# The driving product of a selective scan, divided between VectorE and GpSimd

## The chip, the cores and the metric

One Trainium2 chip; the kernel runs on all 8 cores at once, as one program. The metric is the device time of one execution in microseconds (us), that of the slowest core. A core has TensorE (PE), VectorE (DVE), ScalarE (ACT), GpSimd (POOL) and SyncE (SP, which issues DMAs), each with its own in-order stream of instructions; they meet only at semaphores. Tiles lie in SBUF with 128 partitions, and TensorE writes into four PSUM banks of 128 x 1024 f32, `bank0` to `bank3`.

## The reference

Two transformer-like blocks in a row: the first has attention with a decay and a gated mixture of experts, the second a selective state-space mixer and a routed mixture of experts. The change lies in the mixer's scan. Cut to what matters:

```python
def step(h, inp):                       # over the tokens t, for each channel (256) and state n (16)
    x_t, dt_t, B_t, C_t = inp
    dA = jnp.exp(dt_t[..., None] * A[None])
    dB = dt_t[..., None] * B_t[:, None, :]
    h = dA * h + dB * x_t[..., None]    # dB * x is the "driving" product
    y_t = jnp.sum(h * C_t[:, None, :], axis=-1)
    return (h, y_t)
...
y = y + D[None, None, :] * x_in
return y * jax.nn.silu(z) @ W_out
```

After it the second block's experts add a shared expert, `(sh @ sWd.T + sbd) * 0.1`, whose bias `sbd` the second part of the diff touches.

## The kernel before

Each core has one batch's 1024 tokens in channel-major tiles (channels on partitions) and returns one chunk of 256 tokens, its own. The tokens are laid so that the 768 of the other chunks (`LEAD`) come first and the own 256 (`LEAD:N`) last. The 256 inner channels are two halves `h` = 0, 1 of 128 partitions.

`selective_scan` (called by `mixer`, behind `mixer_input`) loops over the 16 states n. `t.u` holds dt times x, `t.span` the summed dt from a token to the own chunk (and plain dt for the own tokens). The state that enters the own chunk is a weighted sum over the 768 tokens ahead (a "fold"); only the own 256 tokens are scanned. For each state n:

- TensorE: `spread_b(n)` (L2314, two matmuls) copies B's row n over all partitions into `bank2` (`psB`), `spread_c(n)` (L2319) C's own 256 columns into `bank3`, `add_y(n)` (L2323) adds the weighted states of both halves into y. Its order is spread_c(n+1), spread_b(n+2), add_y(n).
- ScalarE: the exponential of half 0 (L2361) into `bank0`, `copy_c(n)` (L2355), the exponential of half 1 (L2361) into `bank1`, then `copy_b(n+1)` (L2350), which copies `psB` to the SBUF tile `t.Bs` (3 buffers).
- VectorE: fold of half 0 and of half 1 (L2385, 768 columns, with a read of the accumulator), scan of half 0 and of half 1 (L2391, 256 columns), then `drive(n+1)` (L2373): `psB` times `t.u` for half 0, all 1024 columns, into `t.g` (4 buffers).
- GpSimd: `drive(n+1)` (L2406): `t.Bs` times `t.u` for half 1, all 1024 columns; then `weighted(n)` (L2415): both halves' scanned states times C.

The waits that tie them: spread_b(n+1) waits for VectorE's drive(n) (`driven`), copy_b(n) for spread_b(n), both drives for copy_b(n) (`b_saved`), fold h1 for its exponential (`decayed`) and GpSimd's drive (`pool_driven`), the exponential for the scan of the same half one step before (`scanned`), weighted(n) for copy_c(n) and both scans, add_y(n) for weighted(n), copy_c(n) for spread_c(n). The order on each engine is written out by hand; the only DMA of this part of the kernel, the load of the experts' weights, is issued ahead of it.

In `experts`, GpSimd first scales `sbd` (L2603), then two blocks of the shared expert's activations (L2606, `shared_scaled`); ScalarE's last activation (L2598) uses the scaled `sbd` and waits for a semaphore of its own, also called `sbd`.

Of the kernel before, what the change touches and what calls it, by code (L numbers as in the profile page):

```python
# [10 lines left out]
ALU = mybir.AluOpType  # L11
# [9 lines left out]
LEAD = T - OWN  # L21
PAD = 4
B = 1
N = B * T
# [1187 lines left out]
def after(engine, sem, count):  # L1212

    if type(count) is not int:
        engine.wait_ge(sem, count)
    elif count > 0:
        engine.wait_ge(sem, count)
# [1072 lines left out]
def selective_scan(m, t):  # L2290

    nc = m.nc
    names = ("b_spread", "c_spread", "b_saved", "c_saved", "decayed", "driven", "pool_driven", "folded", "scanned", "weighted",
             "y_added", "y_gated", "summed")
    z = semaphores(m.sem, "ss_", names)
    dA = [m.bank[h] for h in range(HALVES)]
    psB = m.bank[2]
    y = m.bank[3][:, 0:HALVES * OWN]  # L2300
    psC = m.bank[3][:, SUP:SUP + OWN]
    out = m.bank[0][:, 0:OWN]
    by_half = lambda v: v.rearrange("p (h c) -> p h c", h=HALVES)
    pieces = [(a, a + SUP) for a in range(0, T, SUP)]
    GB, BB, CB, AHEAD = t.g.shape[1], t.Bs.shape[1], t.Cs.shape[1], 2
    assert HALVES * OWN == SUP

    with nc.Block() as block:
        @block.tensor
        def _(pe):  # L2310
            def spread_b(n):
                after(pe, z.driven, n)
                for a, c in pieces:
                    mm = nc.tensor.matmul(psB[:, a:c], t.sel[:, n, :], t.stack[:, a:c], start=True, stop=True)  # L2314
                mm.then_inc(z.b_spread, 1)

            def spread_c(n):
                after(pe, z.c_saved, n)
                nc.tensor.matmul(psC, t.sel[:, n + DS, :], t.stack[:, LEAD:N], start=True, stop=True).then_inc(z.c_spread, 1)  # L2319

            def add_y(n):
                pe.wait_ge(z.weighted, n + 1)
                nc.tensor.matmul(y, m.ident[:, :], t.g_read[:, n % 2, :, :].rearrange("p h t -> p (h t)"), start=False,  # L2323
                                 stop=n == DS - 1, skip_group_check=True).then_inc(z.y_added, 1)

            spread_b(0)
            spread_c(0)
            for h in range(HALVES):
                nc.tensor.matmul(y[:, h * OWN:(h + 1) * OWN], t.diag[:, h * P:(h + 1) * P], t.xs[:, h, LEAD:N], start=(h == 0),
                                 stop=False, skip_group_check=True)  # L2330
            spread_b(1)
            for n in range(DS):
                if n + 1 < DS:
                    spread_c(n + 1)
                if n + AHEAD < DS:
                    spread_b(n + AHEAD)
                add_y(n)

            for h in range(HALVES):
                pe.wait_ge(z.y_gated, 1)  # L2340
                mm = nc.tensor.matmul(out, m.l("w_out")[:, h * D:(h + 1) * D], t.yz[:, h, :], start=(h == 0),
                                      stop=(h == HALVES - 1))
            mm.then_inc(z.summed, 1)

        @block.scalar
        def _(act):
            def copy_b(n):
                act.wait_ge(z.b_spread, n + 1)
                after(act, z.pool_driven, n - BB + 1)
                nc.scalar.activation(t.Bs[:, n % BB, :], psB[:, :], ACT.Copy).then_inc(z.b_saved, 1)  # L2350

            def copy_c(n):
                act.wait_ge(z.c_spread, n + 1)
                after(act, z.weighted, n - CB + 1)
                nc.scalar.activation(t.Cs[:, n % CB, :], psC, ACT.Copy).then_inc(z.c_saved, 1)  # L2355

            copy_b(0)
            for n in range(DS):
                for h in range(HALVES):
                    after(act, z.scanned, HALVES * (n - 1) + h + 1)  # L2360
                    nc.scalar.activation(dA[h][:, :], t.span[:, h, :], ACT.Exp,  # L2361
                                         scale=t.A[:, h * DS + n:h * DS + n + 1]).then_inc(z.decayed, 1)
                    if h == 0:
                        copy_c(n)
                if n + 1 < DS:
                    copy_b(n + 1)

        @block.vector
        def _(dve):
            def drive(n):  # L2370
                dve.wait_ge(z.b_saved, n + 1)
                after(dve, z.weighted, n - GB + 1)
                nc.vector.tensor_tensor(t.g[:, n % GB, 0, :], psB[:, :], t.u[:, 0, :], ALU.mult).then_inc(z.driven, 1)  # L2373

            drive(0)
            for n in range(DS):
                for h in range(HALVES):
                    g = t.g[:, n % GB, h, 0:LEAD]
                    dve.wait_ge(z.decayed, HALVES * n + h + 1)
                    if h:  # L2380
                        dve.wait_ge(z.pool_driven, n + 1)
                    else:
                        dve.wait_ge(z.driven, n + 1)
                    at = (n % 2) * HALVES + h
                    nc.vector.tensor_tensor_reduce(g, dA[h][:, 0:LEAD], g, 1.0, 0.0, ALU.mult, ALU.add,  # L2385
                                                   t.carry[:, at:at + 1]).then_inc(z.folded, 1)
                for h in range(HALVES):
                    g = t.g[:, n % GB, h, LEAD:N]
                    at = (n % 2) * HALVES + h
                    dve.wait_ge(z.folded, HALVES * n + h + 1)  # L2390
                    nc.vector.tensor_tensor_scan(g, dA[h][:, LEAD:N], g, t.carry[:, at:at + 1], ALU.mult,  # L2391
                                                 ALU.add).then_inc(z.scanned, 1)
                if n + 1 < DS:
                    drive(n + 1)
            dve.wait_ge(z.y_added, DS)
            nc.vector.tensor_tensor(t.yz[:, :, :], by_half(y), t.sz[:, :, :], ALU.mult).then_inc(z.y_gated, 1)
            x = m.xC[:, LEAD:N]
            dve.wait_ge(z.summed, 1)
            nc.vector.scalar_tensor_tensor(out=x, in0=out, scalar=m.gated(1, 2, 0), in1=x, op0=ALU.mult, op1=ALU.add)

        @block.gpsimd
        def _(pool):
            def drive(n):
                pool.wait_ge(z.b_saved, n + 1)
                after(pool, z.weighted, n - GB + 1)
                nc.gpsimd.tensor_tensor(t.g[:, n % GB, 1, :], t.Bs[:, n % BB, :], t.u[:, 1, :], ALU.mult).then_inc(z.pool_driven, 1)  # L2406

            drive(0)
            for n in range(DS):
                if n + 1 < DS:  # L2410
                    drive(n + 1)
                pool.wait_ge(z.c_saved, n + 1)
                pool.wait_ge(z.scanned, HALVES * (n + 1))
                after(pool, z.y_added, n - 1)
                nc.gpsimd.tensor_tensor(t.g_read[:, n % 2, :, :], t.g[:, n % GB, :, LEAD:N],  # L2415
                                        t.Cs[:, n % CB, :].unsqueeze(1).broadcast_to([P, HALVES, OWN]),
                                        ALU.mult).then_inc(z.weighted, 1)
# [77 lines left out]
def expert_sums(m, tmp, norm, gating):  # L2495
# [1 line left out]


    nc = m.nc
    names = ("up", "gelu", "spread", "shared_scaled", "scaled", "used", "biased", "added", "stored", "sbd")  # L2500
    z = semaphores(m.sem, "ex_", names)
    PAIR = 2
    PER_E = FC // PAIR
# [7 lines left out]
    SHARED = 0.1  # L2511
    gelu = tmp[:, 0:GELUS * W].rearrange("p (u c) -> p u c", u=GELUS)
    scaled = tmp[:, GELUS * W:(GELUS + XB) * W].rearrange("p (u c) -> p u c", u=XB)
    yb = tmp[:, (GELUS + XB) * W:(GELUS + XB) * W + OWN]
    sbd = m.small[:, 40:41]

    up = [m.bank[i][:, SUP:SUP + W] for i in (0, 1, 3)]
# [15 lines left out]
    with nc.Block() as block:  # L2533
# [43 lines left out]
        def _(act):  # L2577
# [15 lines left out]
            gating.finish_on_scalar(act)  # L2593
            for c in range(GELUS_FIRST, STEPS):
                activate(c)
            act.wait_ge(z.sbd, 1)
            act.wait_ge(z.used, STEPS)
            nc.scalar.activation(yb, acc, ACT.Identity, bias=sbd).then_inc(z.biased, 1)  # L2598

        @block.gpsimd  # L2600
        def _(pool):
            pool.wait_ge(m.exp_loaded, 16)
            nc.gpsimd.tensor_scalar(sbd, m.l("sbd"), SHARED, None, ALU.mult).then_inc(z.sbd, 1)  # L2603
            for c in range(PER_E):
                pool.wait_ge(z.gelu, c + 1)
                nc.gpsimd.tensor_scalar(scaled[:, c % XB, :], gelu[:, c % GELUS, :], SHARED, None,  # L2606
                                        ALU.mult).then_inc(z.shared_scaled, 1)
# [75 lines left out]
```

## Time and profile before

| | us |
|---|---|
| median of 2 runs (590.67 and 592.41) | 591.54 |
| the profiled execution, its own time | 589.85 |
| its span, slowest core (core 7) | 588.0 |
| spans of all cores | 583.8 to 588.0 |
| VectorE busy over the span | 423.4 (72%) |
| ScalarE busy | 363.1 (62%) |
| GpSimd busy | 249.9 (42%) |
| TensorE busy (matmul) | 465.2 (79%) |

The rows further down come from one profiled execution, of its slowest core; times count from the span's start. A row of a group names the line, engine and operation, out<-in by the program's names, then the times. All of the mixer's SBUF tiles are cut from one tensor and have one name there, `mixer_arena`; so the line tells them apart. The profile's own time is the span and what lies around it, 1.85 us more.

### The profile page before, as it was taken

How to read it: one execution, taken by the hardware profiler on the slowest of the kernel's cores; microseconds unless marked ns; L12 is line 12 of the kernel's file. 1: busy time of each engine (PE TensorE's matmuls, PEld its weight loads, DVE VectorE, ACT ScalarE, POOL GpSimd, SP SyncE). 2: the span in 40 equal slices, each digit the busy share in tenths (PEclk: the TensorE clock that was granted, in tenths of full speed). 3: DMA queues.
4: the chain of work that ended last, by engine and by line, in shares of the span. 5: the costliest groups of instructions: out<-in, count | busy, mean ns of one | idle time of the engine just before them, and what ended most of it. 6: DMA issues, size and time to landing. Idle time of an engine off the chain costs nothing. (4 is left out here: it accounts for less than half of the span.)

```text
span 588.0 us, 9115 instructions; the slowest of 8 cores (583.8 to 588.0 us)
## 1 busy us (share of the span) xinstructions
PE 465.2 (79%) x2952; PEld 229.3 (39%) x2952; DVE 423.4 (72%) x880; ACT 363.1 (62%) x631; POOL 249.9 (42%) x453
## 2 busy tenths in 40 slices
PE   2813999999999999746799989589556377775897
PEld 2600443443443343433466653255331111111685
DVE  3589889889989985366676635566688899995432
ACT  3661788888888889655422630476377578773642
POOL 4257888777777777400000000003203378873200
PEclk9855899999999999977799999789877555555799
DMA  5046834853400000000000000000170000000000
GB/s 140 16 116 191 255 97 114 279 171 108 118 24 2 1 3 2 1 0 1 1 0 0 2 2 0 0 1 1 43 284 0 1 1 0 1 0 1 2 0 10
DMA packets 9440, 29.22 MB, mean 50 GB/s; under 512 B 2480, under 2 KB 3376, under 8 KB 9008
## 3 DMA queue, kind: packets, MB, share of 16 engines
q1 hardware_dynamic: 7804, 26.33, 14.9%
q10 hardware_dynamic: 1204, 1.77, 1.1%
q0 software_dynamic: 384, 0.53, 0.4%
q8 instruction: 24, 0.39, 0.3%
q14 instruction: 24, 0.20, 0.1%
HBM read 23.38 MB, written 5.24 MB: 49 GB/s over the span
## 5 line engine op out<-in xcount | busy, mean ns | idle before, releaser
L1165 ACT ACTIVATE attention_arena<-bank 128x512 f32<-128x512 f32 x256 | 140.8, 597 | 36.4 <-PE bank L1020 30.2
L1146 DVE CUSTOM_DVE_ANT_0 attention_arena<-bank,attention_arena 128x1024 f32<-128x1024 f32 x128 | 149.6, 1221 | 4.4 <-PE bank L1007 3.9
L932 POOL TENSOR_TENSOR attention_arena<-attention_arena 128x256 f32<-128x256 f32 x128 | 76.6, 613 | 23.7 <-DVE attention_arena L1146 22.5
L1086 PE MATMUL bank<-attention_arena 128*32 128x256 f32 x1024 | 81.6, 391 | 0.4 <-ACT attention_arena L1165 0.2
L1950 POOL TENSOR_TENSOR scaled_low<-ffn_tile,scaled_high 128x512 fp32r<-128x512 f32 x8 | 10.3, 1289 | 158.3 <-ACT scaled_high L2011 158.3
L1007 PE MATMUL bank<-attention_arena 64*128 64x512 bf16 x256 | 51.9, 403 | 21.3 <-DMA attention_arena<-k_parts 11.8
L2406 POOL TENSOR_TENSOR mixer_arena<-mixer_arena 128x1024 f32<-128x1024 f32 x16 | 37.6, 2347 | 21.1 <-ACT mixer_arena L2350 21.1
L2361 ACT ACTIVATE bank<-mixer_arena 128x1024 f32<-128x1024 f32 x32 | 35.8, 1118 | 8.3 <-DVE mixer_arena L2391 8.3
L1056 PE MATMUL bank<-attention_arena 51*128 51x256 bf16 x384 | 37.6, 274 | 2.9 <-ACT attention_arena L1165 1.3
L2323 PE MATMUL bank<-mixer_arena,ident 128*128 128x512 f32 x32 | 33.2, 1141 | 8.1 <-POOL mixer_arena L2415 8.0
L1020 PE MATMUL bank<-ident,attention_arena 128*128 128x128 f32 x256 | 39.6, 290 | 0.0
L2314 PE MATMUL bank<-mixer_arena,sel_n 96*128 96x512 bf16 x32 | 16.5, 620 | 24.7 <-DVE mixer_arena L2373 13.6
L1020 PEld LDWEIGHTS bank<-ident,attention_arena 128*128 128x128 f32 x256 | 28.2, 145 | 16.4 <-ACT attention_arena L1165 12.4
L1086 PEld LDWEIGHTS bank<-attention_arena 128*32 128x32 f32 x1024 | 20.2, 108 | 35.3 <-ACT attention_arena L1165 24.5
L2385 DVE CUSTOM_DVE_ANT_0 mixer_arena<-bank,mixer_arena 128x768 f32<-128x768 f32 x32 | 29.4, 955 | 2.5 <-POOL mixer_arena L2406 0.2
L1056 PEld LDWEIGHTS bank<-attention_arena 51*128 51x128 bf16 x384 | 11.0, 94 | 44.4 <-ACT attention_arena L1165 33.0
L1007 PEld LDWEIGHTS bank<-attention_arena 64*128 64x128 bf16 x256 | 12.5, 94 | 33.4 <-DMA attention_arena<-q_parts 12.1
L2583 ACT ACTIVATE ex_tmp<-bank,late 128x256 f32<-128x256 f32 x36 | 15.1, 470 | 14.7 <-PE bank L2539 14.4
L1106 DVE CAST attention_arena<-bank 3x512 bf16<-3x512 f32 x16 | 11.0, 689 | 18.1 <-PE bank L1030 18.1
L2618 DVE TENSOR_TENSOR ex_tmp<-ex_tmp,bank 128x512 f32<-128x512 f32 x16 | 10.3, 683 | 19.0 <-PE bank L2551 18.5
L2350 ACT ACTIVATE mixer_arena<-bank 128x1024 f32<-128x1024 f32 x16 | 16.4, 1024 | 10.8 <-PE bank L2314 10.8
L623 POOL TENSOR_SCALAR_AFFINE_SELECT sel_n<-sel_n 96x256 bf16<-96x256 bf16 x48 | 19.3, 403 | 7.4 <-POOL sel_n L623 0.5
(376 smaller groups left out, 981.0 us busy)
## 6 DMA issues: line engine op xcount, KB each, us to landing
late<-exp_w SPq DMA_DIRECT2D x1, 4694.5 KB, 17.2
attention_arena<-q_parts SPq DMA_DIRECT2D x32, 96.0 KB
ffn_tile<-ffn_w SPq DMA_DIRECT2D x1, 3072.0 KB, 15.6
attention_arena<-before_folded SPq DMA_DIRECT2D x8, 144.0 KB
attention_arena<-k_parts SPq DMA_DIRECT2D x24, 48.0 KB
att_tile<-att_w SPq DMA_DIRECT2D x1, 1037.0 KB, 8.3
attention_arena<-q_parts SPq DMA_DIRECT2D x16, 64.0 KB
attention_arena<-q_folded SPq DMA_DIRECT2D x7, 144.0 KB
```

The costliest lines, as they stand in the source:

```text
L623: step(nc.gpsimd.affine_select(out=rows, in_=rows, compare_op=ALU.not_equal, fill=1.0, base=-part * 2 * DS - first, pattern=[[-1, count], ...
L932: nc.gpsimd.tensor_tensor(own(k), own(k), t.rowmax[:, k % 32:k % 32 + 1].broadcast_to([P, 2 * P]), ALU.subtract).then_inc(z.lowered, 1)
L1007: mm = nc.tensor.matmul(score[k % 2][:, h * SUP:(h + 1) * SUP], t.q[g % 2][rows, e, u % 2, i * P:(i + 1) * P], t.k[g % 2][rows, e, u % 2, ...
L1020: mm = nc.tensor.transpose(tile[:, (2 * q + i) * P:(2 * q + i + 1) * P], own(k)[:, s * P:(s + 1) * P], m.ident[:, :])
L1056: mm = nc.tensor.matmul(tiles[tile_of(b, e) % 3][:, q * 2 * P:(q + 1) * 2 * P], t.kf[g % 2][rows, q, keys:keys + P], t.qf[rows, g % 2, q, ...
L1086: mm = nc.tensor.matmul(pv[32 * h:32 * (h + 1), :], t.vstat[g % 2][:, j, h, :], t.probsT[:, b % PROBS, h // 2, h % 2, :], start=(s == 0), ...
L1146: nc.vector.tensor_tensor_reduce(weighted(k), score[k % 2][:, :], t.decay[:, start:start + T], 1.0, NEG, ALU.mult, ALU.max, t.rowmax[:, k ...
L1165: nc.scalar.activation(t.probsT[:, b % PROBS, e].rearrange("p q t -> p (q t)"), tiles[tile_of(b, e) % 3], ACT.Exp).then_inc(z.emptied, 1)
L2323: nc.tensor.matmul(y, m.ident[:, :], t.g_read[:, n % 2, :, :].rearrange("p h t -> p (h t)"), start=False, stop=n == DS - 1, skip_group_che ...
L2361: nc.scalar.activation(dA[h][:, :], t.span[:, h, :], ACT.Exp, scale=t.A[:, h * DS + n:h * DS + n + 1]).then_inc(z.decayed, 1)
L2385: nc.vector.tensor_tensor_reduce(g, dA[h][:, 0:LEAD], g, 1.0, 0.0, ALU.mult, ALU.add, t.carry[:, at:at + 1]).then_inc(z.folded, 1)
L2406: nc.gpsimd.tensor_tensor(t.g[:, n % GB, 1, :], t.Bs[:, n % BB, :], t.u[:, 1, :], ALU.mult).then_inc(z.pool_driven, 1)
```

## The change

VectorE's `drive` covers only the 768 columns ahead. The own 256 columns of half 0 become a second product on GpSimd, right behind its `drive` of half 1, with a new semaphore `own_driven`. The scan of half 0 waits for it, and `copy_b` now waits for `own_driven` instead of `pool_driven` before it overwrites a buffer of `t.Bs`. In `experts` the semaphore `sbd` is removed; ScalarE waits for the first `shared_scaled` instead, which GpSimd issues behind the scaling of `sbd`.

```diff
-    names = ("b_spread", "c_spread", "b_saved", "c_saved", "decayed", "driven", "pool_driven", "folded", "scanned", "weighted",
+    names = ("b_spread", "c_spread", "b_saved", "c_saved", "decayed", "driven", "pool_driven", "own_driven", "folded", "scanned", "weighted",
...
             def copy_b(n):
                 act.wait_ge(z.b_spread, n + 1)
-                after(act, z.pool_driven, n - BB + 1)
+                after(act, z.own_driven, n - BB + 1)
...
             def drive(n):
                 dve.wait_ge(z.b_saved, n + 1)
                 after(dve, z.weighted, n - GB + 1)
-                nc.vector.tensor_tensor(t.g[:, n % GB, 0, :], psB[:, :], t.u[:, 0, :], ALU.mult).then_inc(z.driven, 1)
+                nc.vector.tensor_tensor(t.g[:, n % GB, 0, 0:LEAD], psB[:, 0:LEAD], t.u[:, 0, 0:LEAD],
+                                        ALU.mult).then_inc(z.driven, 1)
...
                     at = (n % 2) * HALVES + h
+                    if h == 0:
+                        dve.wait_ge(z.own_driven, n + 1)
                     dve.wait_ge(z.folded, HALVES * n + h + 1)
...
                 nc.gpsimd.tensor_tensor(t.g[:, n % GB, 1, :], t.Bs[:, n % BB, :], t.u[:, 1, :], ALU.mult).then_inc(z.pool_driven, 1)
+                nc.gpsimd.tensor_tensor(t.g[:, n % GB, 0, LEAD:N], t.Bs[:, n % BB, LEAD:N], t.u[:, 0, LEAD:N],
+                                        ALU.mult).then_inc(z.own_driven, 1)
...
-    names = ("up", "gelu", "spread", "shared_scaled", "scaled", "used", "biased", "added", "stored", "sbd")
+    names = ("up", "gelu", "spread", "shared_scaled", "scaled", "used", "biased", "added", "stored")
...
-            act.wait_ge(z.sbd, 1)
+            act.wait_ge(z.shared_scaled, 1)
             act.wait_ge(z.used, STEPS)
...
-            nc.gpsimd.tensor_scalar(sbd, m.l("sbd"), SHARED, None, ALU.mult).then_inc(z.sbd, 1)
+            nc.gpsimd.tensor_scalar(sbd, m.l("sbd"), SHARED, None, ALU.mult)
```

## Rows read from the trace of the kernel before

**Rows 1.** Table by stretches, the scan: PE, PEld, DVE, ACT, POOL busy, PEclk, DMA share, GB/s.

```profile
463.50:534.50 71.00, 50.53 (x77) 11.85 (x76) 68.39 (x112) 54.89 (x63) 55.99 (x31) 0.50 0.00 0
```

**Rows 2.** Waits, 463 to 538 us: waiter <- awaited, total us, times, longest.

```profile
POOL mixer_arena L2406 <- ACT mixer_arena L2350: 21.1, 16, 8.2
...
PE bank L2314 <- DVE mixer_arena L2373: 13.6, 15, 3.5
ACT mixer_arena L2350 <- PE bank L2314: 10.8, 15, 5.6
...
DVE mixer_arena L2385 <- POOL mixer_arena L2406: 0.2, 1, 0.2
```

**Rows 3.** Timeline, scan: start, length, engine, line, operation, count [idle before <-releaser].

```profile
466.04 0.96 DVE L2385 CUSTOM_DVE_ANT_0 mixer_arena<-bank,mixer_arena 128x768 f32<-128x768 f32 x1 [0.20 <-POOL mixer_arena L2406]
...
472.11 1.12 ACT L2361 ACTIVATE bank<-mixer_arena 128x1024 f32<-128x1024 f32 x1 [0.53 <-DVE mixer_arena L2391]
472.45 0.42 PE L2319 MATMUL bank<-mixer_arena,sel_n 96*128 96x256 bf16 x1
472.63 1.20 DVE L2373 TENSOR_TENSOR mixer_arena<-bank,mixer_arena 128x1024 f32<-128x1024 f32 x1
473.16 0.37 ACT L2355 ACTIVATE mixer_arena<-bank 128x256 f32<-128x256 f32 x1
...
473.96 1.27 POOL L2415 TENSOR_TENSOR mixer_arena<-mixer_arena 128x512 f32<-128x512 f32 x1
...
475.28 2.08 PE L2323 MATMUL bank<-mixer_arena,ident 128*128 128x512 f32 x2 [0.36 <-POOL mixer_arena L2415]
...
475.73 1.39 DVE L2391 TENSOR_TENSOR_SCAN mixer_arena<-bank,mixer_arena 128x256 f32<-128x256 f32 x2
476.06 2.35 POOL L2406 TENSOR_TENSOR mixer_arena<-mixer_arena 128x1024 f32<-128x1024 f32 x1 [0.83 <-ACT mixer_arena L2350]
...
476.51 1.12 ACT L2361 ACTIVATE bank<-mixer_arena 128x1024 f32<-128x1024 f32 x1 [0.53 <-DVE mixer_arena L2391]
477.04 1.20 DVE L2373 TENSOR_TENSOR mixer_arena<-bank,mixer_arena 128x1024 f32<-128x1024 f32 x1
477.15 0.42 PE L2319 MATMUL bank<-mixer_arena,sel_n 96*128 96x256 bf16 x1
477.61 0.38 ACT L2355 ACTIVATE mixer_arena<-bank 128x256 f32<-128x256 f32 x1
477.88 1.11 ACT L2361 ACTIVATE bank<-mixer_arena 128x1024 f32<-128x1024 f32 x1
...
478.36 1.27 POOL L2415 TENSOR_TENSOR mixer_arena<-mixer_arena 128x512 f32<-128x512 f32 x1
...
479.26 0.95 DVE L2385 CUSTOM_DVE_ANT_0 mixer_arena<-bank,mixer_arena 128x768 f32<-128x768 f32 x1
479.36 1.02 ACT L2350 ACTIVATE mixer_arena<-bank 128x1024 f32<-128x1024 f32 x1 [0.36 <-PE bank L2314]
...
480.46 2.35 POOL L2406 TENSOR_TENSOR mixer_arena<-mixer_arena 128x1024 f32<-128x1024 f32 x1 [0.83 <-ACT mixer_arena L2350]
```

**Rows 4.** Single lines: count, ns min/median/max, first and last start, form.

```profile
L2373 DVE TENSOR_TENSOR mixer_arena<-bank,mixer_arena x16: 1195/1198/1224, 463.5 to 529.9; 128x1024 f32<-128x1024 f32 x16
...
L2406 POOL TENSOR_TENSOR mixer_arena<-mixer_arena x16: 2344/2347/2350, 463.5 to 528.9; 128x1024 f32<-128x1024 f32 x16
...
L2415 POOL TENSOR_TENSOR mixer_arena<-mixer_arena x16: 1262/1270/1277, 469.3 to 534.5; 128x512 f32<-128x512 f32 x16
...
L932 POOL TENSOR_TENSOR attention_arena<-attention_arena x128: 610/613/616, 51.6 to 225.0; 128x256 f32<-128x256 f32 x128
...
L2618 DVE TENSOR_TENSOR ex_tmp<-ex_tmp,bank x16: 678/683/689, 556.7 to 581.9; 128x512 f32<-128x512 f32 x16
```

**Rows 5.** Single lines of the experts stage, columns as in rows 4.

```profile
L2606 POOL TENSOR_SCALAR ex_tmp<-ex_tmp x2: 1501/1511/1521, 550.8 to 552.5; 128x512 f32<-128x512 f32 x2
...
L2598 ACT ACTIVATE ex_tmp<-bank,small x1: 475/475/475, 584.9 to 584.9; 128x256 f32<-128x256 f32 x1
```

## The prediction

> **What bounds the kernel now.** I read the page first: VectorE is the busiest engine after TensorE over the whole span, but the change touches one stage, so the share that counts is that stage's. The table by stretches for 463.5 to 534.5 us [rows 1] shows the scan: 71.0 us, VectorE busy 68.39 us (96%), GpSimd 55.99 (79%), ScalarE 54.89, TensorE 50.53 with a granted clock of 0.50, which is the 1.2 GHz level. Taken alone, this says "VectorE is the bound, take work off it".
>
> The list of waits for the stage [rows 2] says who follows whom. GpSimd waits for the copy of B (L2350) in each of 16 steps, that copy waits for TensorE's spread of B (L2314) in 15, and the spread waits for VectorE's drive (L2373) in 15. VectorE itself waited for GpSimd once, 0.2 us (at 466.04, in the first step [rows 3]), and for nothing after that. The drive starts at 472.63 and 477.04 [rows 3], and 16 drives lie between 463.5 and 529.9 [rows 4], so a step is 4.41 us of VectorE work back to back.
>
> The third view is the timeline of one and a half steps [rows 3], read for what would be late next. There is a second ring, which takes two steps. Numbering steps from 0, it runs: weighted(1) on GpSimd starts at 473.96; add_y(1) on TensorE 475.28; TensorE works in order, so spread_c(3) starts only at 477.15, behind it; copy_c(3) on ScalarE 477.61; ScalarE works in order too, so its second exponential of step 3 starts at 477.88, and copy_b(4) comes behind that; drive(4) on GpSimd follows, and weighted(3) stands behind drive(4) in GpSimd's order.
>
> Its links, all from starts in [rows 3]: weighted to add_y 1.32; add_y to spread_c 1.87; spread_c to copy_c 0.46; copy_c to exponential 0.27; exponential to copy_b at the earliest 1.05 (as from 472.11 to 473.16, where an exponential of the same form was followed by a copy whose spread, started at 472.45 and 0.42 long, was done before); copy_b to GpSimd's drive 1.10 (479.36 to 480.46); drive to the next weighted 2.30 (476.06 to 478.36). The sum is 8.37 us for two steps. VectorE gives it 8.81 (two times 4.405). So the ring has 0.44 us of slack per two steps, and one sees it: copy_b(4) could start at 477.88 + 1.05 = 478.93, and starts at 479.36. The front of the ring is already tight: copy_c(3) comes 1.10 after its exponential (476.51 to 477.61) where copy_c(2) came after 1.05, so it already waits a little for TensorE.
>
> **The change, part by part.** *VectorE's drive covers 768 columns instead of 1024.* A VectorE product of 512 columns takes 683 ns, one of 1024 takes 1198 ns [rows 4]: 1.006 ns a column, so 256 columns less save 0.26 us a step. VectorE's own step would be 4.41 - 0.26 = 4.15 us. What follows the drive (the spread of B, its copy, GpSimd's drive) comes 0.26 us earlier.
>
> *GpSimd's second product, 256 columns, 16 times.* The form of the trace nearest to it is the 128x256 product of two SBUF tiles at L932: 610 to 616 ns, median 613 [rows 4]. The bounds: from below its length less the overlap that consecutive GpSimd instructions show (2.347 long, the next starts after 2.30), 0.57; from above the line through the 512 and 1024 column products (1270 and 2347 [rows 4]), which at 256 gives 0.73. I take 0.59, near the row of the same shape. GpSimd's work in a step becomes 2.30 + 0.59 + 1.27 = 4.16 us, hardly more than VectorE's 4.15, and before it had 0.83 idle per step [rows 3], so as a sum of work it just fits. But it stands in the order between drive(n+1) and weighted(n), so it lies inside the ring: 8.37 + 0.59 = 8.96 us for two steps, 4.48 a step, against 4.405 now.
>
> The trace has VectorE doing a column of such a product in 1.006 ns and GpSimd in 613/256 = 2.4 ns [rows 4]. The Trainium skill, "GPSIMD Engine Reference", section 4.1, speaks against moves of this kind: elementwise work with two inputs belongs on VectorE, as GpSimd is about two times slower. Its section 3.1 has about 2.6 cycles an element, from which I estimate 0.55 us for 256 columns at 1.2 GHz; by that the ring would be 8.92 and the sum below 0.26 us smaller.
>
> *Where the lateness comes out.* With weighted later, add_y, spread_c, copy_c and the second exponential of the step come later. Fold h1(3) starts at 479.26 and its exponential ends at 477.88 + 1.11 = 478.99 [rows 3]: 0.27 us of cover now, which VectorE's own 0.26 saving uses up alone. So VectorE, which waits for nothing now, will wait at the second fold (L2385) in nearly every step, and its saved 0.26 turns into that wait and some more.
>
> *The new wait of VectorE on own_driven before scan h0.* Behind it on VectorE stand both scans and the next drive. GpSimd's drive(3) starts at 476.06, so own(3) would end by 476.06 + 2.30 + 0.61 = 478.97, against a scan of step 3 that starts 4.41 after the one at 475.73, at 480.14 [rows 3]: 1.17 us of cover; even 0.26 less leaves 0.9. Cost nothing; without the cover it would be own's lateness one for one. copy_b now waits on own_driven of three steps before: two steps of cover, nothing. In the first step VectorE already waits for GpSimd, so its saving there goes into that wait (0.46 in place of 0.2).
>
> *The semaphore sbd.* ScalarE's last activation (L2598, at 584.9) now waits on the first shared_scaled, which is L2606 at 550.8 [rows 5]. It stands behind the same GpSimd instruction in order; 32 us of cover, no cost.
>
> **The sum.** In the interval between drives 1 and 2 nothing late has come round yet, and 0.26 is won; in the next it is handed back, as the first late exponential meets the second fold. From then on the ring sets the pace. Counting 13 intervals of 4.48 - 4.405 = 0.075 us, the stage becomes longer by 1.0 us. The bounds: a product slot of 0.57 gives (8.94/2 - 4.405) x 13 = 0.85; a slot of 0.73 gives (9.10/2 - 4.405) x 13 = 1.9; if a copy can only start when the exponential before it has ended (1.12 instead of 1.05), 0.45 more, 2.4 in all. The profiled execution took 589.85 us for a span of 588.0, so it becomes about 590.9; the median of the runs shown is 591.54, 1.7 above that execution, and becomes **592.5 us**. A measurement of this kernel can tell some 2%, 12 us, from no change: this is no change that can be told.
>
> **The rivals.** *The saving goes through (faster).* If the ring doesn't close, because GpSimd's second product takes no more than 0.44 or overlaps the first more deeply than consecutive instructions do now, VectorE keeps the pace: 14 intervals of 0.26, 3.6 us, 587.9. For it: VectorE is 96% busy and the only engine without waits. The other ring, through ScalarE and VectorE, would allow it: scan to exponential 0.78, to copy_c 1.05, to the second exponential 0.27, its length 1.11, second fold to scan 0.88 (the step's 4.41 less 1.31 from scan to drive and 2.22 from drive to that fold), 4.09 in all [rows 3]. Against it: 0.44 lies under every row for such a product. Chance 0.13.
>
> *GpSimd's product is held (slower).* If it can't start, or runs slowed, while VectorE works in the same memory, its slot grows; from 0.44 on each 0.1 costs 0.05 us a step. Held for one fold (L2385, 0.95 us [rows 3]) the slot is 1.54, the ring 9.91, a step 4.96: 13 x 0.55 = 7.2 us, 598.7. Against it: GpSimd's 1024-column product has run beside drives, folds and scans all along, within 2344 to 2350 ns [rows 4]; nothing held it. By the Trainium skill, "SBUF — State Buffer", section "Who interferes with whom", VectorE and GpSimd contend when the VectorE instruction has two inputs in SBUF; here each has one in a bank, and the even 2344 to 2350 agrees. Chance 0.07.
>
> *The slot is close to the slack*, so that ring and VectorE balance: 590 to 591.5. Chance 0.1. The forecast itself, 591.5 to 594.5, has 0.7.
>
> **The range.** 589.3 to 595.0 holds the forecast with its bounds (0.85 to 2.4 on a median that is itself known to 0.9), and the balanced case; it leaves out the full saving and the held product. All cases lie within 2%; faster by over 2% has 0.01, slower by over 2% has 0.02 (a hold longer than one fold), within 2% 0.97.
>
> **What the changed profile would show.** VectorE's drive 128x768 near 0.94 us; a GpSimd 128x256 product near 0.61; drives 4.45 to 4.55 us apart in the mean, with pairs of unequal length possible, since the ring takes two steps; a wait of VectorE's fold L2385 for ScalarE's exponential in most steps, of some 0.2 to 0.4 us; copy_c waiting for TensorE's spread_c; copy_b waiting for TensorE much less than now; GpSimd's idle time before its drive shrunk from 0.83 to under 0.4 but not gone. If drives come 4.15 apart, the ring was mine only; if the 256-column product takes over 0.75 us, or scan h0 waits on own_driven, the size or the place of the cost is wrong.

## The result, and the profile after

The changed kernel is slower by a little: the ratio to the kernel before is 1.0061, with a 95% interval of 1.0043 to 1.0080, that is 3.6 us (2.5 to 4.7) on 590.33 us. The medians of all runs are 594.3 us (43 runs) and 590.33 us (42 runs); the ratio leaves disturbed executions out, the medians don't. The forecast was 592.5 us, 1.0 us slower than before, with a range of 589.3 to 595.0. Sign and mechanism hold; the size is above the largest bound of the sum (2.4 us), and part of it comes from a stage that the sum had not got.

The single lines of the changed kernel on its slowest core, columns as in [rows 4]; they answer to the rows of VectorE's drive and GpSimd's products there.

```profile
L2373 DVE TENSOR_TENSOR mixer_arena<-bank,mixer_arena x16: 928/931/956, 467.2 to 535.1; 128x768 f32<-128x768 f32 x16
...
L2409 POOL TENSOR_TENSOR mixer_arena<-mixer_arena x16: 2342/2348/2351, 467.3 to 533.9; 128x1024 f32<-128x1024 f32 x16
...
L2410 POOL TENSOR_TENSOR mixer_arena<-mixer_arena x16: 719/726/728, 469.6 to 536.2; 128x256 f32<-128x256 f32 x16
...
L2420 POOL TENSOR_TENSOR mixer_arena<-mixer_arena x16: 1257/1267/1272, 473.5 to 539.9; 128x512 f32<-128x512 f32 x16
```

VectorE's drive became 0.27 us shorter, and yet the 16 drives span 67.9 us (467.2 to 535.1), where they spanned 66.4. GpSimd's new product takes 726 ns. Its neighbours are as long as before: nothing hampers them.

The waits of the changed kernel, 463 to 545 us, to be read beside [rows 2]:

```profile
PE bank L2323 <- POOL mixer_arena L2420: 18.4, 16, 2.2
POOL mixer_arena L2409 <- ACT mixer_arena L2350: 12.1, 16, 8.2
...
ACT mixer_arena L2350 <- PE bank L2314: 5.8, 2, 5.6
ACT mixer_arena L2355 <- PE bank L2319: 4.7, 14, 0.5
...
DVE mixer_arena L2386 <- ACT bank L2361: 4.4, 14, 0.5
```

Three things changed sides. copy_b (L2350) no longer waits for TensorE in every step, only twice; copy_c (L2355) waits for TensorE's spread_c 14 times, 0.34 us each; and VectorE, which waited for nothing after its first step, waits at the fold (L2386) for ScalarE's exponential 14 times, 0.31 us each. No wait for own_driven shows.

The timeline of the changed kernel shows the ring closed: each of its instructions starts within 0.2 us of the end of the one before it. Columns as in [rows 3].

```profile
488.66 2.35 POOL L2409 TENSOR_TENSOR mixer_arena<-mixer_arena 128x1024 f32<-128x1024 f32 x1 [0.22 <-ACT mixer_arena L2350]
...
489.86 0.93 DVE L2373 TENSOR_TENSOR mixer_arena<-bank,mixer_arena 128x768 f32<-128x768 f32 x1
...
490.97 0.73 POOL L2410 TENSOR_TENSOR mixer_arena<-mixer_arena 128x256 f32<-128x256 f32 x1
...
491.66 1.27 POOL L2420 TENSOR_TENSOR mixer_arena<-mixer_arena 128x512 f32<-128x512 f32 x1
...
492.98 2.07 PE L2323 MATMUL bank<-mixer_arena,ident 128*128 128x512 f32 x2 [1.09 <-POOL mixer_arena L2420]
...
494.44 0.93 DVE L2373 TENSOR_TENSOR mixer_arena<-bank,mixer_arena 128x768 f32<-128x768 f32 x1
494.85 0.42 PE L2319 MATMUL bank<-mixer_arena,sel_n 96*128 96x256 bf16 x1
495.30 0.38 ACT L2355 ACTIVATE mixer_arena<-bank 128x256 f32<-128x256 f32 x1 [0.27 <-PE bank L2319]
...
495.58 1.11 ACT L2361 ACTIVATE bank<-mixer_arena 128x1024 f32<-128x1024 f32 x1
...
496.62 1.01 ACT L2350 ACTIVATE mixer_arena<-bank 128x1024 f32<-128x1024 f32 x1
496.72 0.96 DVE L2386 CUSTOM_DVE_ANT_0 mixer_arena<-bank,mixer_arena 128x768 f32<-128x768 f32 x1 [0.25 <-ACT bank L2361]
...
497.71 2.35 POOL L2409 TENSOR_TENSOR mixer_arena<-mixer_arena 128x1024 f32<-128x1024 f32 x1 [0.21 <-ACT mixer_arena L2350]
```

From GpSimd's drive to its drive two steps later it is 9.05 us: 2.31 to the product, 0.69 to weighted, 1.32 to add_y, 1.87 to spread_c, 0.45 to copy_c, 0.28 to the exponential, 1.04 to copy_b (now right behind the exponential), 1.09 to the drive. That is 4.53 a step. The fold at 496.72 waits only because the exponential of 495.58 is late.

The stages say where the time went. Each value is the median of the 8 cores of one profiled execution, from the first and last starts of the single lines (L2373, weighted, and VectorE's last addition).

| us | before | after |
|---|---|---|
| span's start to first drive | 460.4 | 461.2 |
| first to last drive | 66.4 | 67.9 |
| last drive to last weighted | 4.6 | 4.8 |
| last weighted to last addition (experts) | 50.4 | 51.3 |

The scan lost 1.7 us on every core alike. The experts' stage, in which the change does almost nothing, lost another 0.9. In the two stages together that is 2.6 us, at the lower end of what the times say. The fastest core of an execution agrees with it: its span is 585.2 us in the median of the changed kernel's executions, and 582.4 to 582.7 in three series of the kernel before. The first row differs by more between the cores of one execution (458 to 468 us over the runs here) than between the kernels.

### The profile page after: what moved, and what is told of

Same layout as the page of the kernel before. It is cut to its first block and busy times, and to the rows that moved or that the text cites. A ratio compares the mean times of both kernels' runs of the same rounds, so it can differ in the third digit from the quotient of the medians.

```text
span 593.9 us, 9147 instructions; the slowest of 8 cores (585.9 to 593.9 us)
## 1 busy us (share of the span) xinstructions
PE 469.7 (79%) x2952; PEld 231.2 (39%) x2952; DVE 420.8 (71%) x880; ACT 363.0 (61%) x631; POOL 261.1 (44%) x469
## 5 line engine op out<-in xcount | busy, mean ns | idle before, releaser
L932 POOL TENSOR_TENSOR attention_arena<-attention_arena 128x256 f32<-128x256 f32 x128 | 76.8, 613 | 30.3 <-DVE attention_arena L1146 29.2
L2409 POOL TENSOR_TENSOR mixer_arena<-mixer_arena 128x1024 f32<-128x1024 f32 x16 | 37.6, 2348 | 12.1 <-ACT mixer_arena L2350 12.1
L1020 PE MATMUL bank<-ident,attention_arena 128*128 128x128 f32 x256 | 40.9, 297 | 0.0
L2386 DVE CUSTOM_DVE_ANT_0 mixer_arena<-bank,mixer_arena 128x768 f32<-128x768 f32 x32 | 30.6, 957 | 7.2 <-ACT bank L2361 4.4
L1007 PEld LDWEIGHTS bank<-attention_arena 64*128 64x128 bf16 x256 | 12.6, 95 | 37.0 <-DVE attention_arena L1146 11.8
L2394 DVE TENSOR_TENSOR_SCAN mixer_arena<-bank,mixer_arena 128x256 f32<-128x256 f32 x32 | 22.2, 735 | 0.0
```

The costliest lines, as they stand in the source:

```text
L932: nc.gpsimd.tensor_tensor(own(k), own(k), t.rowmax[:, k % 32:k % 32 + 1].broadcast_to([P, 2 * P]), ALU.subtract).then_inc(z.lowered, 1)
L1007: mm = nc.tensor.matmul(score[k % 2][:, h * SUP:(h + 1) * SUP], t.q[g % 2][rows, e, u % 2, i * P:(i + 1) * P], t.k[g % 2][rows, e, u % 2, ...
L1020: mm = nc.tensor.transpose(tile[:, (2 * q + i) * P:(2 * q + i + 1) * P], own(k)[:, s * P:(s + 1) * P], m.ident[:, :])
```

## Experiments

Theory R is the ring. Its rivals are G (GpSimd's added work is the bound, wherever it stands in the order) and V (the scan's new wait, or VectorE and GpSimd hampering each other). The ratios are to the kernel before on the same chip; "drives" is the span from the first to the last of 16 drives, "experts" as in the table above, both medians of 8 cores of one profiled execution. The last column is the span of the fastest core of an execution, median over all executions, less that of the kernel before (for the changed kernel, of the three series of the other runs); e2_c_early_alone and e5_sbd_alone, with the stages as before, show its scatter. All runs but e2_c_early_alone and e11_end_later have the second part of the change (the semaphore `sbd`) too; e5_sbd_alone has only that.

| run | ratio (95% interval) | drives | experts | fastest core |
|---|---|---|---|---|
| before | 1 | 66.4 | 50.4 | 0 |
| changed | 1.0061 (1.0043 to 1.0080) | 67.9 | 51.3 | +2.5 to +2.8 |
| e1_split_c_early | 0.9950 (0.9918 to 0.9982) | 63.2 | 49.8 | -4.2 |
| e2_c_early_alone | 0.9998 (0.9959 to 1.0038) | 66.4 | 50.5 | -0.3 |
| e3_add_alone | 1.0069 (1.0032 to 1.0105) | 68.5 | 51.0 | +2.7 |
| e4_remove_alone | 1.0013 (0.9977 to 1.0049) | 64.7 | 51.5 | -1.2 |
| e5_sbd_alone | 1.0024 (1.0001 to 1.0046) | 66.4 | 50.4 | +0.7 |
| e6_128_cols | 0.9977 (0.9947 to 1.0007) | 66.6 | 52.0 | +1.2 |
| e9_own_last | 1.0004 (0.9985 to 1.0024) | 66.1 | 50.9 | -0.4 |
| e10_add_one_column | 0.9985 (0.9954 to 1.0017) | 67.9 | 51.3 | +2.9 |
| e11_end_later | 1.0028 (0.9989 to 1.0066) | 66.4 | 52.9 | +2.6 |

The ratio goes by the slowest core, and it doesn't rank differences of this size in every run: by it e10_add_one_column and e6_128_cols look no slower than the kernel before, while their stages and their fastest cores are longer. In the profiled executions of e5_sbd_alone, e6_128_cols, e9_own_last and e10_add_one_column one pair of neighbouring cores took 56.0 to 57.9 us for the experts, at a mean granted clock of about 0.8 there, against 50 to 52 on the other six. So the readings below go by the stages.

**Cut the ring, keep the work.** On TensorE only, in the changed kernel:

```diff
             spread_b(1)
+            spread_c(1)
             for n in range(DS):
-                if n + 1 < DS:
-                    spread_c(n + 1)
                 if n + AHEAD < DS:
                     spread_b(n + AHEAD)
+                    spread_c(n + AHEAD)
                 add_y(n)
```

> The changed kernel with one change of TensorE's order: spread_c(n+2) is issued ahead of add_y(n) instead of behind it; GpSimd and VectorE do exactly what they do in the changed kernel. Theory R (the ring: GpSimd's 0.69 us slot delays add_y, and behind it spread_c, copy_c, the second exponential and copy_b): the ring is cut, drives come 4.15 to 4.25 us apart, the 16 drives span 63.5 to 64.5 us (before 66.4, changed 67.9), fold h1 no longer waits for ScalarE, and the kernel is some 2.5 us faster than before and 4 to 5 us faster than the changed one. Theory G (GpSimd's added work itself is the bound, at whatever place): drives stay at 4.5, no difference from the changed kernel. Theory V (the wait of the scan on own_driven, or VectorE and GpSimd hampering each other): also no difference from the changed kernel.

```profile
490.38 0.73 POOL L2410 TENSOR_TENSOR mixer_arena<-mixer_arena 128x256 f32<-128x256 f32 x1
...
490.89 0.42 PE L2319 MATMUL bank<-mixer_arena,sel_n 96*128 96x256 bf16 x1
491.07 1.27 POOL L2420 TENSOR_TENSOR mixer_arena<-mixer_arena 128x512 f32<-128x512 f32 x1
...
492.30 2.35 POOL L2409 TENSOR_TENSOR mixer_arena<-mixer_arena 128x1024 f32<-128x1024 f32 x1
492.39 0.50 PEld L2323 LDWEIGHTS bank<-mixer_arena,ident 128*128 128x128 f32 x2 [1.78 <-POOL mixer_arena L2420]
...
492.96 0.93 DVE L2373 TENSOR_TENSOR mixer_arena<-bank,mixer_arena 128x768 f32<-128x768 f32 x1
```

These are rows of its timeline. spread_c (490.89) now runs ahead of add_y (492.39), so it no longer cares how late weighted is. The drives span 63.2 us, a little under the expected 63.5 to 64.5, 4.7 less than in the changed kernel, 3.2 less than before, and the kernel is 0.5% faster than before. No fold waits for ScalarE. GpSimd's drive (492.30) follows its weighted without a wait: GpSimd has the same work as in the changed kernel and does a step in 4.22 us (2.30 to the product, 0.69 to weighted, 1.23 to the next drive). GpSimd's work, the scan's wait and what runs side by side are as in the changed kernel, and the 4.53 is gone: G and V are out. This version beats both kernels. GpSimd's work is what comes next, though: the drives come 4.14 apart from the second to the eighth interval and 4.20 to 4.22 after that.

Not all of the gain is the ring's. On five cores of this execution TensorE's clock stood at 1.00 (2.4 GHz) for some 7 us, from 2 to 3 us behind the last weighted on, and the experts' part takes 49.7 to 49.8 us there; on the three cores where it stayed at 0.50 (1.2 GHz) it takes 50.3 to 50.4, as before.

**The same order alone**, in the kernel before, so that the gain isn't put down to the order itself:

> The kernel before with the same new order on TensorE, and VectorE's drive of 1024 columns as it was. Theory R: VectorE is the bound at 4.41 us a step whatever TensorE's order, so 16 drives span 66.4 us and the time stays the same, within 0.2 us of the scan. If the order were worth something by itself (a rival to the reading of the run above), the drives would come closer here as well, by 0.1 us or more a step.

Drives 66.4 us, ratio 0.9998. The order is worth nothing as long as VectorE has 1024 columns to drive.

**The added product alone.** GpSimd writes it to a spare tile; VectorE is untouched. Not shown: the tile itself, and `copy_b`, which waits for `own_driven` as in the changed kernel.

```diff
                 nc.gpsimd.tensor_tensor(t.g[:, n % GB, 1, :], t.Bs[:, n % BB, :], t.u[:, 1, :], ALU.mult).then_inc(z.pool_driven, 1)
+                nc.gpsimd.tensor_tensor(t.spare[:, n, :], t.Bs[:, n % BB, LEAD:N], t.u[:, 0, LEAD:N],
+                                        ALU.mult).then_inc(z.own_driven, 1)
```

> One part alone: GpSimd's 256-column product is added at its place, but into a spare tile that nobody reads (it is extra work), VectorE keeps its drive of 1024 columns and waits for nothing new; copy_b waits for own_driven as in the changed kernel. Theory R: the ring sets the pace all the same, 4.53 us a step, the 16 drives span 68.0 to 68.5 us, the scan is 1.6 to 2.4 us longer than before, about the changed kernel's or up to 0.6 more, so VectorE's saved 0.26 us is worth nothing there. Theory V (the scan's new wait costs the time): as fast as before, 66.4 us, as VectorE waits for nothing new. Theory G: 4.41 us a step, as GpSimd's work of 4.3 us still fits into VectorE's 4.41.

```profile
L2374 DVE TENSOR_TENSOR mixer_arena<-bank,mixer_arena x16: 1195/1196/1225, 458.3 to 526.8; 128x1024 f32<-128x1024 f32 x16
...
L2408 POOL TENSOR_TENSOR mixer_arena<-mixer_arena x16: 719/724/729, 460.7 to 527.9; 128x256 f32<-128x256 f32 x16
```

These are its single lines, on core 0. A product that nobody reads or waits for in the scan costs 2.1 us of drives, 0.6 more than the whole change: so that is what VectorE's shorter drive was worth there. The loss doesn't need the scan's wait, and that half of V is out a second time. The step is 4.57 us (68.5 / 15), not the expected 4.53; the next run shows why.

**The shorter drive alone.** The kernel leaves out the own 256 columns of half 0 from state 4 on, so its output is not the reference's.

```diff
-                nc.vector.tensor_tensor(t.g[:, n % GB, 0, :], psB[:, :], t.u[:, 0, :], ALU.mult).then_inc(z.driven, 1)
+                to = N if n < GB else LEAD
+                nc.vector.tensor_tensor(t.g[:, n % GB, 0, 0:to], psB[:, 0:to], t.u[:, 0, 0:to],
+                                        ALU.mult).then_inc(z.driven, 1)
```

> The other part alone: VectorE drives 768 columns from state 4 on (1024 in the first four), nobody drives the own 256 columns of half 0 there (this product is left out, so half 0's own tokens are scanned over old values), and GpSimd does what it did before. Theory R: the ring has 0.44 us of slack in 8.81, so the step falls to 4.2 us, by the ring at 8.37/2 = 4.19 or by VectorE's 4.15; the 16 drives span 63.8 to 64.3 us, and the time is 2 to 2.7 us less than before. Theory G or V: the same, 4.15. If VectorE were not the bound before, nothing changes.

```profile
489.89 0.93 DVE L2374 TENSOR_TENSOR mixer_arena<-bank,mixer_arena 128x768 f32<-128x768 f32 x1
...
494.11 0.93 DVE L2374 TENSOR_TENSOR mixer_arena<-bank,mixer_arena 128x768 f32<-128x768 f32 x1
...
498.47 0.93 DVE L2374 TENSOR_TENSOR mixer_arena<-bank,mixer_arena 128x768 f32<-128x768 f32 x1
...
502.61 0.93 DVE L2374 TENSOR_TENSOR mixer_arena<-bank,mixer_arena 128x768 f32<-128x768 f32 x1
```

Drives 64.7 us: 1.7 less than before, though 0.4 short of what was expected. The drives (rows of its timeline, core 0) come 4.22, 4.36 and 4.14 apart, 12.72 for three steps, where 4.19 a step was expected. A ring of three steps fits that, through VectorE: weighted to add_y 1.33, spread_c 1.87, copy_c 0.46, exponential 0.27, then VectorE's fold 1.16, scan 0.88, drive 1.31, spread of B 0.98, copy_b 1.08, GpSimd's drive 1.10, weighted 2.31, together 12.75, from rows of this trace and [rows 3]. No run cuts this ring alone, so it rests on sums; but three other runs check the sum. These are the drives of e3_add_alone, core 0:

```profile
481.11 1.20 DVE L2374 TENSOR_TENSOR mixer_arena<-bank,mixer_arena 128x1024 f32<-128x1024 f32 x1
...
485.76 1.20 DVE L2374 TENSOR_TENSOR mixer_arena<-bank,mixer_arena 128x1024 f32<-128x1024 f32 x1
...
490.39 1.20 DVE L2374 TENSOR_TENSOR mixer_arena<-bank,mixer_arena 128x1024 f32<-128x1024 f32 x1
...
494.81 1.20 DVE L2374 TENSOR_TENSOR mixer_arena<-bank,mixer_arena 128x1024 f32<-128x1024 f32 x1
```

| three steps, us | ring of two steps, times 1.5 | ring of three | drives measured |
|---|---|---|---|
| e3_add_alone (slot 0.69, drive to spread of B 1.26) | 13.59 | 13.72 | 13.70 |
| e10_add_one_column (0.57, 1.25) | 13.41 | 13.59 | 13.57 |
| e6_128_cols (0.42, 1.11) | 13.19 | 13.30 | 13.28 |
| changed (0.69, 0.98) | 13.59 | 13.44 | 13.58 in the mean |

The longer ring sets the pace, the two-step ring in the changed kernel and the three-step one in the others. VectorE's drive is a link of the three-step ring alone: that is why e3_add_alone loses more than the whole change. In the times the gain of e4_remove_alone is not seen (1.0013): the experts' stage gave 1.1 us back.

**Half the columns.** `LEAD` becomes `N - 128` in both products of half 0.

> The changed kernel with half the columns moved: GpSimd's second product covers the last 128 columns, VectorE's drive 896. By the line through GpSimd's products (726 ns at 256 columns, 1270 at 512, 2347 at 1024) 128 columns take 0.46 us, a slot of 0.42. Theory R: the ring is 8.37 + 0.42 = 8.79 for two steps, 4.40 a step, so it takes back all of VectorE's 0.13: 16 drives span 66.2 to 66.7 us, the scan is as long as before. Theory G or V (no ring; the added work or wait counts): in proportion to the columns, half of the changed kernel's loss, 67.1 us, or half of the saving, 64.6, where nothing hinders it.

GpSimd's product of 128 columns took 455 ns, the drives span 66.6 us. Half the move costs an eighth of the whole one's loss (0.2 of 1.5 us): it is a threshold, as a ring with slack gives, not a share.

**The product behind weighted.** GpSimd's order becomes drive, weighted, product; TensorE's order is that of the changed kernel.

> The changed kernel with GpSimd's two instructions swapped: drive of half 1, weighted, and only then the 256-column product; TensorE's order as in the changed kernel. Theory R: weighted is no longer delayed, so the ring through add_y and copy_c is back at 4.19 a step, but the product now ends 4.3 us after GpSimd's drive began, and the first scan waits for own_driven: a second ring (product, scan, drive, spread, copy, GpSimd's drive) of 8.85 for two steps. Drives span 66.5 to 67.0 us in place of 67.9; fold h1 no longer waits for ScalarE, the scan waits for GpSimd instead. Theory G: 67.9, as GpSimd does the same work. Theory V (the wait on own_driven is what costs): far longer than the changed kernel, as that wait grows by 1.3 us a step.

Drives 66.1 us, a little under the expected 66.5 to 67.0, 1.8 less than in the changed kernel with the same work; G is out here too. The loss goes when weighted isn't delayed, though the scan does wait for the product now; two rows of its timeline:

```profile
492.23 0.72 POOL L2412 TENSOR_TENSOR mixer_arena<-mixer_arena 128x256 f32<-128x256 f32 x1
...
492.99 1.39 DVE L2394 TENSOR_TENSOR_SCAN mixer_arena<-bank,mixer_arena 128x256 f32<-128x256 f32 x2 [0.31 <-POOL mixer_arena L2412]
```

**Why 726 ns and not 613?** As e3_add_alone, with one column spread over the second operand:

```diff
-                nc.gpsimd.tensor_tensor(t.spare[:, n, :], t.Bs[:, n % BB, LEAD:N], t.u[:, 0, LEAD:N],
+                nc.gpsimd.tensor_tensor(t.spare[:, n, :], t.Bs[:, n % BB, LEAD:N],
+                                        t.A[:, n:n + 1].broadcast_to([P, OWN]),
```

> As the run that only adds GpSimd's product into a spare tile, but its second operand is one column of the exponents' factors, spread over the 256 columns, as in the attention's product at L932 (so the values of this unread product differ). If the second operand's width is why the product took 0.726 us and not 0.613, it now takes 0.61 to 0.62, and by theory R the ring falls from 4.53 to 4.48 and the 16 drives span 67.7 to 68.0 us in place of 68.5. If the stage is the reason (other engines at work, the neighbours in GpSimd's queue), it stays at 0.72 and 68.5.

```profile
L2408 POOL TENSOR_TENSOR mixer_arena<-mixer_arena x16: 611/614/617, 464.1 to 530.9; 128x256 f32<-128x256 f32 x16
```

614 ns, and the drives span 67.9 us instead of 68.5: 0.11 us less in the slot, 0.04 us less a step, a third, as the ring of three steps has it. The row used for the price, L932, is of that kind: it is a subtraction whose second operand is one column of `rowmax`. The Trainium skill, "GPSIMD Engine Reference", section 2.1, says that a two-input body takes its operands through one read port, at some 2.5 cycles an element. The products with two full operands agree: (2348 - 726) / 768 = 2.11 ns a column, by estimate 2.5 cycles at that page's 1.2 GHz. That the port is why one column is cheaper was not tried.

**The semaphore alone.**

> Only the second part of the change: the semaphore sbd is removed, ScalarE's last activation waits for the first shared_scaled; the scan is that of the kernel before. As forecast (32 us of cover): no difference; 16 drives in 66.4 us, 50.3 to 50.5 us from the last weighted to the last addition, TensorE's clock rising 2.8 to 3.2 us behind the experts' first matmul as before. If this part is behind the longer experts' stage of the changed kernel (51.2 to 51.7 us, the rise at 4.7 to 5.7 us), the longer stage shows here with the old scan.

Drives 66.4, experts 50.3 to 50.5 on six cores: it does nothing to the stages, as forecast. The ratio of 1.0024 has its interval just above 1; on the other two cores, one of the pairs named above, the experts took 56.4 us, and nothing ties that to this edit, as runs with other edits have it too.

**Why are the experts longer?** In the kernel before, with VectorE's gating product of y done three times behind the scan:

```diff
+            step = m.dve.on(dve)
+            for _ in range(2):
+                step(nc.vector.tensor_tensor(t.yz[:, :, :], by_half(y), t.sz[:, :, :], ALU.mult))
             nc.vector.tensor_tensor(t.yz[:, :, :], by_half(y), t.sz[:, :, :], ALU.mult).then_inc(z.y_gated, 1)
```

> The kernel before, whose scan loop is untouched; behind it VectorE repeats the gating product of y (128x512) twice, so everything after the scan starts 1.4 to 1.7 us later, by about as much as in the changed kernel. Theory C1: the experts' stage is longer in the changed kernel (51.3 us from the last weighted to the last addition, against 50.4) because the scan ends later against the moment at which TensorE's clock is granted its upper level; then that moment, 16.0 us behind the last weighted before, moves here too, and the stage grows by something else than the 1.4 to 1.7 us put in. Theory C2: the clock's rise hangs on the experts' own first matmuls alone, so it comes 1.4 to 1.7 us later and the stage grows by that amount and no more, 51.8 to 52.1 us.

Three fences of the table by stretches follow, each of core 1, in stretches of 2 us from the first matmul of the experts' hidden layer: before, changed, and this run. Columns are as in [rows 1], with the count of instructions in brackets; the number behind the engines' is the granted clock.

```profile
544.40:546.40 2.00, 2.00 (x6) 1.64 (x6) 1.39 (x9) 1.50 (x2) 0.00 (x0) 0.50 0.04 8
546.40:548.40 2.00, 2.00 (x9) 1.69 (x8) 1.69 (x10) 1.44 (x4) 0.93 (x1) 0.79 0.01 4
548.40:550.40 2.00, 2.00 (x12) 1.47 (x10) 1.41 (x5) 1.93 (x5) 1.92 (x2) 1.00 0.00 0
```

```profile
547.40:549.40 2.00, 2.00 (x7) 1.59 (x6) 1.35 (x8) 1.50 (x2) 0.00 (x0) 0.50 0.04 8
549.40:551.40 2.00, 2.00 (x6) 1.60 (x5) 1.68 (x10) 0.97 (x3) 0.86 (x1) 0.50 0.02 4
551.40:553.40 2.00, 2.00 (x7) 1.59 (x6) 1.48 (x5) 1.14 (x4) 1.88 (x2) 0.58 0.00 0
553.40:555.40 2.00, 2.00 (x11) 1.43 (x10) 0.00 (x0) 1.60 (x6) 0.29 (x1) 1.00 0.00 0
```

```profile
545.80:547.80 2.00, 2.00 (x7) 1.60 (x6) 1.36 (x8) 1.50 (x2) 0.00 (x0) 0.50 0.03 8
547.80:549.80 2.00, 2.00 (x6) 1.60 (x5) 1.67 (x10) 0.97 (x3) 0.86 (x1) 0.50 0.01 4
549.80:551.80 2.00, 2.00 (x8) 1.66 (x7) 1.48 (x5) 1.35 (x4) 1.88 (x2) 0.76 0.00 0
551.80:553.80 2.00, 2.00 (x11) 1.41 (x10) 0.00 (x0) 1.74 (x6) 0.28 (x1) 1.00 0.00 0
```

TensorE is busy for all of these stretches, and until the clock rises from 0.50 (1.2 GHz) to 1.00 (2.4 GHz) it does about half as much, 6 or 7 matmuls in 2 us against 11 or 12. By the mean clocks the rise comes 2.8 us behind the first matmul before, 5.7 in the changed kernel, 5.0 in this run. From that matmul to the last addition it is 37.1, 38.6 and 38.2 us: a rise later by 2.9 and 2.1 us costs 1.5 and 1.1, half of it, as half speed does. Of the changed kernel's cores, core 1 has the latest rise; the medians of the eight cores are 3.0, 4.8 and 5.1, and half of 1.8 is the 0.9 that the stage lost. The way from the last weighted to that matmul is 13.2 us in the kernel before and in the changed one alike, and 1.4 longer in this run.

So 1.4 us put in behind the scan, with no other change, makes the way from the last weighted to the last addition 2.5 us longer, 1.1 more than was put in. C2 is out, and of C1 this stands: the rise isn't tied to the experts' own start. e1_split_c_early shows it within one execution: five cores start their first matmul 11.7 or 11.8 us behind the last weighted and three 13.2, and on all eight the clock rises 16.0 to 16.3 us behind it. What sets the moment stays open. It is not the scan's length by itself: the experts' part is longer than before in e4_remove_alone too (51.5 us), whose scan is 1.9 us shorter.

The Trainium skill, "TensorE: Matmul & The Clock Gate", part 1, says that the activity monitor's window runs freely and doesn't start with the kernel's work; the runs agree as far as the rise came 2.8 to 6.2 us behind the same first matmul of a TensorE that was busy all the while, depending on the kernel and the core.

## Why the prediction was right, and where its size was not

- **The bound and the ring: right.** VectorE's 96% did set the pace before, but the ring was only 5% behind it. The ring was read off as 8.37 us without the product; the trace after has 9.05 with a slot of 0.69, that is 8.36. Cutting it (e1_split_c_early) or taking the product out of it (e9_own_last) removes the loss, and the added product alone (e3_add_alone) makes it, there through the ring of three steps.
- **VectorE's saving: right.** 0.27 us a step against 0.26, and it goes into the fold's wait for the exponential, 0.31 us at 14 folds, where 0.2 to 0.4 was forecast. It was won once (drives 4.15 apart between 1 and 2) and handed back in the next interval.
- **The product's slot: mis-sized.** "I take 0.59, near the row of the same shape" was the step that missed; it measured 0.69, within the bounds of 0.57 and 0.73. The row had the same shape but a one-column second operand, and the line through the stage's own products (0.73 for the length, 0.726 measured) was the better price. L932 was read as a product of two tiles, and is not one. With 0.69 the prediction's own sum is (9.06/2 - 4.405) x 13 = 1.6 us, and the scan lost 1.7.
- **The stage behind: missing.** The sum ended with the scan; what follows was taken to move along unchanged. The clock's later rise cost the experts 0.9 us.
- **The ring of three steps: missed.** It cost nothing here, as it gives the changed kernel 4.48 a step, under the 4.53 of the other ring. But it leaves the kernel before a slack of only 0.07 us a step (13.02 for three steps by the links above, with 1.25 from the drive to the spread of B as in the kernel before, against 3 x 4.405), not the 0.22 that the prediction counted with.
- **The waits put at nothing** (scan on own_driven, copy_b, sbd) cost nothing in any row.
- **The rivals.** The full saving (587.9) did not come here. Its condition was wrong: a slot of 0.44 is where the change breaks even by the prediction's own ring, and with no slot at all that ring still takes 4.19 a step, not 4.15. Most of the saving is there once the ring is cut: e1_split_c_early has VectorE's pace of 4.15 between the drives at 488.81 (the row ahead of those shown) and 492.96. The held product did not come at all: GpSimd's 1024-column product kept its 2348 ns.

1.7 and 0.9 us make 2.6, and the fastest core lost as much. The slowest core, which the metric takes, lost 3.6, with an interval from 2.5: whether up to 1 us more comes from elsewhere, such as the spread of the cores ahead of the scan, stays open.

That 594.3 lies inside the range of 589.3 to 595.0 is in part luck. The forecast started from 591.54, a median of two runs, and the median of 42 is 590.33. The change itself was put at 1.0 us, at most 2.4, and measured 3.6, with an interval from 2.5.

## What to carry to other kernels

When an engine is busy 96% without waits, follow one buffer round all engines for two or three steps before taking work off it, and add up every ring that you find, not only the first: a ring with a slack of 5% decides what the move is worth, and here an instruction of 0.7 us put between two others on the less busy engine ate a saving of 0.27 on the busiest. If moved work has to stand in such a ring, look for the in-order engine in it that makes someone wait for something unrelated (spread_c behind add_y) and reorder there. Take the price of an added instruction from rows with the same operands, not only the same shape.

## What the runs showed of the hardware

TensorE's clock rose 2.8 to 6.2 us behind the first of the same unbroken row of matmuls. It differed between kernels that differ only ahead of that row, and less between the cores of one execution (2.8 to 3.9 us before). That moves a stage of 50 us by up to 1.7 us, as much as the change itself did. GpSimd's 128x256 product takes 0.61 us if its second operand is one column, and 0.73 if both are full.
